# Key parts written to DRAM once, clears and weights spread over the first layer's turns, stacks filled by VectorE, maxima seven steps ahead

## The diff under test

- Each of the three parts of the keys is written to DRAM once for each half of the heads (6 writes a row instead of 12), and the stacks are read back in three pieces each (RUNS) instead of one.
- The clears of the routed buffer are cut so that each piece covers a row's share of every expert's area, two pieces in each of turns 1 to 8 instead of four in each of turns 0 to 3; a row's sends wait for that row's pieces. The weights of the experts and of the last network, four loads ahead of the turns before, become ten loads, two in each of turns 0 to 4, behind the turn's key writes.
- Rows 4 and 5 are chosen each by itself; the turns in which rows are sent change, and for rows 0, 1 and 3 the tiles are sent around the next row's power operation.
- The stacks for keys and values are filled with ones by VectorE, one in each of six blocks, instead of by GpSimd.
- The maxima run seven steps ahead instead of five, and the steps of the work beside them move; GpSimd copies a row's values after that row's layer input instead of before.

```diff
--- before
+++ after
@@ -91,7 +91,9 @@
     NB = 2 * B * S // P + E - 1
     PARTS = [(0, 2), (1, 1), (2, 0), (0, 1), (1, 0), (0, 0)]
+    RUNS = [(0, 3, 0), (3, 2, 1), (5, 1, 2)]
     SETS = 4
     MASKROW = len(PARTS) * DK
     MAXROW = MASKROW + 1
@@ -103,18 +105,19 @@
     STEPS = len(TILES)
     UNITS = PAIRS * QT
     assert UNITS == STEPS
-    LEAD = 5
-    OT_AT, ONT_AT, WO_AT, MT_AT = (1, 2), 4, 5, 12
+    LEAD = 7
+    OT_AT, ONT_AT, WO_AT, MT_AT = (1, 3), 5, 7, 11
     def query_steps(t):
-        return (1, 3, 5) if t < -1 else (7, 10, 14)
-    BATCHES = [(0, 2), (2, 4), (4, 6), (6, 7), (7, 8)]
+        return (1, 3, 5) if t < -1 else (5, 9, 13)
+    BATCHES = [(0, 2), (2, 4), (4, 5), (5, 6), (6, 7), (7, 8)]
     CHOSEN_AT = {last + 3: k for k, (_, last) in enumerate(BATCHES[:-1])}
-    SENT_AT = {5: [0], 6: [1], 7: [2], 8: [3], 9: [4], 10: [5, 6]}
+    SENT_FIRST = {6: 0, 7: 1, 8: 3}
+    SENT_LAST = {7: 2, 8: 4, 9: 5, 10: 6}
     UB, YB, PB = 4, 4, 3
     with ExitStack() as stack:
...
@@ -460,21 +463,23 @@
             sp.wait_ge(pads_set, 1)
             sp.dma_start(gb_pad[0:1, :], gate_b.rearrange("(a d) -> a d", a=1)).then_inc(biases_in, 16)
             sp.dma_start(b2_pad[0:1, :], f_b2.rearrange("(a d) -> a d", a=1)).then_inc(biases_in, 16)
-            for dst, src in ((ew1[:], e_w1.rearrange("e c h -> c e h")),
-                             (ew2[:], e_w2.rearrange("e (j p) c -> p e j c", p=P)), (fw1[:], f_w1),
-                             (fw2[:], f_w2.rearrange("(j p) c -> p j c", p=P))):
-                sp.dma_start(dst, src).then_inc(late_in, 16)
+            late = [(ew1[:, e:e + 2], e_w1[e:e + 2].rearrange("e c h -> c e h")) for e in range(0, E, 2)]
+            late += [(ew2[:, e:e + 2], e_w2[e:e + 2].rearrange("e (j p) c -> p e j c", p=P)) for e in range(0, E, 2)]
+            late += [(fw1[:], f_w1), (fw2[:], f_w2.rearrange("(j p) c -> p j c", p=P))]
             def clear(z):
                 if z == 0:
                     sp.wait_ge(zeros_set, 1)
-                rows = E * ROOM // ZCHUNKS
-                sp.dma_start(xs[z * rows:(z + 1) * rows].rearrange("(p r) d -> p (r d)", p=P), zeros)\
-                  .then_inc(xs_cleared, 16)
+                sp.dma_start(xs.rearrange("(e z p r) d -> z e p (r d)", e=E, z=ZCHUNKS, p=P // E)[z], zeros)\
+                  .then_inc(xs_cleared[z // 2], 16)
             def key_stack(b, o):
-                sp.dma_start(ksts[b % SETS][64 * o:64 * o + MASKROW].rearrange("p g k -> p (g k)"), kd[b, o])\
-                  .then_inc(kst_in[b % SETS].sem, 16)
+                for r, n, slot in RUNS:
+                    row = 64 * o + DK * r
+                    sp.dma_start(ksts[b % SETS][row:row + DK * n].rearrange("p g k -> p (g k)"),
+                                 kd[b, o, DK * slot:DK * (slot + n)]).then_inc(kst_in[b % SETS].sem, 16)
             def mask_row(tile, o, src, cols):
                 row = 64 * o + MASKROW
@@ -486,21 +491,22 @@
                     load_x(t + 2)
                 if 2 <= t < B - 1:
                     load_ctx(t + 1)
-                if t < ZTURNS:
-                    for z in range(t * ZCHUNKS // ZTURNS, (t + 1) * ZCHUNKS // ZTURNS):
+                if r0 is not None:
+                    sp.wait_ge(*k_low.upto(r0))
+                    for slot in range(3):
+                        for o in range(2):
+                            sp.dma_start(kd[r0, o, DK * slot:DK * (slot + 1)].rearrange("d (g k) -> (d g) k", k=K),
+                                         kparts[r0 % 2][64 * o:64 * (o + 1), slot])\
+                              .then_inc(kd_written[r0 % 2].sem, 16)
+                    for dst, src in late[2 * t:2 * (t + 1)]:
+                        sp.dma_start(dst, src).then_inc(late_in, 16)
+                if 1 <= t <= B:
+                    for z in range(2 * (t - 1), 2 * t):
                         clear(z)
-                if t == 6:
-                    sp.wait_ge(xs_cleared, 16 * ZCHUNKS)
-                    for qst in qsts:
+                if t == B + 1:
+                    for qst in qsts[1:]:
                         for o in range(2):
                             mask_row(qst, o, onerow, S)
-                if r0 is not None:
-                    sp.wait_ge(*k_low.upto(r0))
-                    for r, (_, kp) in enumerate(PARTS):
-                        for o in range(2):
-                            sp.dma_start(kd[r0, o, DK * r:DK * (r + 1)].rearrange("d (g k) -> (d g) k", k=K),
-                                         kparts[r0 % 2][64 * o:64 * (o + 1), 2 - kp])\
-                              .then_inc(kd_written[r0 % 2].sem, 16)
             def block_in(n):
@@ -527,6 +533,11 @@
                     if o == 0:
                         sp.wait_ge(stacks_set, b + 1)
                     key_stack(b, o)
+                if n == 28:
+                    for r in range(B):
+                        sp.wait_ge(xs_cleared[r], 16 * 2)
+                    for o in range(2):
+                        mask_row(qsts[0], o, onerow, S)
                 if n == 29:
                     sp.wait_ge(colmask_ready, 1)
                 if 29 <= n < 29 + 2 * SETS:
@@ -596,12 +607,14 @@
                 link(pool.tensor_tensor(vrms[:], vrms[:], eps[:, 1], ALU.add))
                 pool.tensor_tensor(rrms[:], vrms[:], neghalf[:], ALU.pow).then_inc(rms_ready.sem, 1)
-            def send(r):
+            def send(r, tiles=range(QT)):
                 pool.wait_ge(*slots_ready.upto(next(k for k, (_, last) in enumerate(BATCHES) if r < last)))
-                for i in range(r * QT, (r + 1) * QT):
+                pool.wait_ge(xs_cleared[r], 16 * 2)
+                for i in tiles:
                     for a in range(2):
-                        pool.indirect_dma_start(xs, bass.IndirectOffsetOnAxis(ap=slot_i[:, a, i:i + 1], axis=0),
-                                                um_all[:, i], None).then_inc(routed.sem, 16)
+                        pool.indirect_dma_start(
+                            xs, bass.IndirectOffsetOnAxis(ap=slot_i[:, a, r * QT + i:r * QT + i + 1], axis=0),
+                            um_all[:, r * QT + i], None).then_inc(routed.sem, 16)
             input_scales(0)
             for e in range(E):
@@ -626,8 +639,12 @@
             base(0)
             for t in TURNS0:
                 r0, _, _, r3 = stages0(t)
+                if t in SENT_FIRST:
+                    send(SENT_FIRST[t], (0,))
                 if r3 is not None:
                     power("x1", r3).then_inc(rstd_ready["x1"].sem, 1)
+                if t in SENT_FIRST:
+                    send(SENT_FIRST[t], (1,))
                 if r0 is not None:
                     if r0 + 1 < B:
                         input_scales(r0 + 1)
@@ -636,18 +653,12 @@
                         .then_inc(k_low.sem, 1)
                     if r0 + 1 < B:
                         base(r0 + 1)
-                for r in SENT_AT.get(t, []):
-                    if r == 0:
-                        pool.wait_ge(xs_cleared, 16 * ZCHUNKS)
-                    send(r)
+                if t in SENT_LAST:
+                    send(SENT_LAST[t])
             send(B - 1)
             pool.wait_ge(gap_ready, 1)
             pool.tensor_tensor(ed[:], euler[:], top2[:, :, 0], ALU.pow).then_inc(ed_ready, 1)
             pool.wait_ge(*routed.upto(2 * NT - 1))
-            for kst in ksts:
-                pool.memset(kst[:], 1.0).then_inc(stacks_set, 1)
-            for v in vsts:
-                pool.memset(v[:], 1.0).then_inc(stacks_set, 1)
             def values(b):
                 pool.tensor_copy(vsts[b % 2][:, :, :, 0:DK], v_all[:, b].rearrange("p k (h d) -> p k h d", d=DK))\
@@ -709,12 +720,13 @@
             for t in TURNS1:
                 b, f, c = stages1(t)
+                if c is not None and c >= 2:
+                    add_experts(c)
+                    layer_input(c)
                 if 1 <= t < B - 1:
                     pool.wait_ge(*ov.filled((t - 1, GROUPS - 1)))
                     values(t + 1)
                 if c is not None and c >= 2:
-                    add_experts(c)
-                    layer_input(c)
                     if c + 2 < B:
                         pool.wait_ge(*x2_ready.upto(c))
                         gather(c + 2)
...
@@ -832,14 +844,14 @@
                     if f is not None:
                         if m == 0:
                             raw_out(f, GROUPS - 1)
-                        if m == ONT_AT:
+                        if m == ONT_AT + 1:
                             a.wait_ge(*misc.filled(("onT", f)))
                             copy(onT[:], misc.slot(("onT", f))[:, 0:S]).then_inc(misc.free(("onT", f)), 1)
                     if 0 <= t + 1 < B and m == MT_AT:
                         a.wait_ge(*misc.filled(("mT", t + 1)))
                         copy(mrows[:], misc.slot(("mT", t + 1)).bitcast(BF16)[0:6 * PAIRS, 0:S])\
                             .then_inc(misc.free(("mT", t + 1)), 1)
```

(21 more changed lines are left out.)

## The computation

```python
x = x + L0_xattn(layernorm(x), ctx)   # one head; keys: own tokens (causal) and ctx; output mixed by a gate
x = x + L0_ffn(layernorm(x))          # 8 experts 128->512->128 with gelu, the top 2 of each token, softmax weights
x = x + L1_xattn(layernorm(x), ctx)   # 16 heads of 8, keys and values from ctx, a mask, output projection
x = x + L1_ffn(layernorm(x))          # 128->512->128, values rounded to 2**-8, piecewise linear gelu
```

## The kernel as it stood

| | before |
|---|---|
| time, median of 3 runs | 612.71 us (612.08 to 613.64) |
| profiled execution | 614.3 us, span 611.8 us |
| TensorE busy | 448.3 us (73%) |
| VectorE busy | 406.2 us (66%) |
| ScalarE busy | 289.5 us (47%) |
| GpSimd busy | 194.9 us (32%) |

### Its profile

One profiled execution on the slowest core, in us unless ns is written; L12 is line 12 of the kernel. 1 busy time (PEld: TensorE's weight loads), 2 busy tenths in 40 slices (PEclk: granted clock), 3 DMA queues, 4 the chain that ended last, 5 costly groups with the idle time before them and its releaser, 6 DMA issues.

```text
span 611.8 us, 10917 instructions
## 1 busy us (share of the span) xinstructions
PE 448.3 (73%) x3546; PEld 281.6 (46%) x3546; DVE 406.2 (66%) x984; ACT 289.5 (47%) x554; POOL 194.9 (32%) x321
## 2 busy tenths in 40 slices
PE   3966989871291999904989989889898885565554
PEld 2654766661191899901123333333343332454444
DVE  3744777855239263215988899998999502498993
ACT  1433444420260456600037777777777883452530
POOL 6423337447339000045473444624200000001100
PEclk9978999986596899965558999999999897788976
DMA  6976653401220278112111122303210000000000
GB/s 200 350 227 225 222 136 88 111 24 43 70 68 23 66 138 175 52 50 59 36 29 27 33 54 48 79 20 80 50 33 3 3 3 1 0 9 19 17 9 17
DMA packets 44581, 44.36 MB, mean 73 GB/s; under 512 B 5855, under 2 KB 38254, under 8 KB 43758
## 3 DMA queue, kind: packets, MB, share of 16 engines
q1 hardware_dynamic: 42118, 39.28, 24.4%
q0 software_dynamic: 2048, 4.20, 2.4%
q10 hardware_dynamic: 360, 0.16, 0.1%
HBM read 19.80 MB, written 20.38 MB: 66 GB/s over the span
## 4 chain that ended last, share of the span: by engine, by line
PE 35%; DVE 29%; SPq 12%; POOL 8%; issue 7%; ACT 5%; DMA 2%; POOLq 0%; ACTq 0%; DVEq 0%
DVE mx L1124 12%; PE ps L1404 6%; SPq L501 6%; PE ps L1417 5%; PE ps L1516 5%; PE ps L1457 4%; POOL routed_dram L603 4%; ACT pT L815 3%; DVE wa L1102 2%; PE ps L1441 2%; SPq L466 2%; PE ps L1552 2%; SPq L472 2%; POOL rstd_x L588 2%; PE ps L1561 2%
## 5 line engine op out<-in xcount | busy, mean ns | idle before, releaser
L1124 DVE TENSOR_REDUCE mx<-ps 128x1 f32<-128x512 f32 x256 | 160.4, 684 | 15.4 <-PE ps L1441 13.2
L815 ACT ACTIVATE pT<-ps 128x512 f32<-128x512 f32 x256 | 139.1, 597 | 28.4 <-PE ps L1457 24.5
L1516 PE MATMUL ps<-pT,vst 128*32 128x256 f32 x1024 | 85.0, 405 | 2.5 <-ACT oraw L730 0.7
L1441 PE MATMUL ps<-kst,qst 49*128 49x512 bf16 x256 | 69.3, 424 | 5.3 <-DVE mx L1124 4.0
L587 POOL TENSOR_TENSOR veps_x<-mv_x,eps 128x2 f32<-128x2 f32 x32 | 6.2, 195 | 193.3 <-DVE mv_x L902 193.2
L1457 PE MATMUL ps<-qst,kst 52*128 52x256 bf16 x512 | 52.3, 280 | 10.0 <-ACT pT L815 9.3
L1404 PE MATMUL ps<-uTs,w1s 128*128 128x128 f32 x312 | 44.3, 288 | 15.6 <-DVE uTs L1111 15.6
L659 POOL DMA_INDIRECT yin<-expert_out_dram,comb_i x32 | 31.3, 978 | 74.3 <-issue 74.3
L1457 PEld LDWEIGHTS ps<-qst,kst 52*128 52x128 bf16 x512 | 16.9, 94 | 68.3 <-issue 64.8
L1404 PEld LDWEIGHTS ps<-uTs,w1s 128*128 128x128 f32 x312 | 40.4, 202 | 17.3 <-DVE uTs L1111 16.7
L800 ACT ACTIVATE hm<-ps 128x512 f32<-128x512 f32 x39 | 23.3, 597 | 51.5 <-PE ps L1404 51.5
(11 more groups left out here) (261 smaller groups left out, 857.1 us busy)
## 6 DMA issues: line engine op xcount, KB each, us to landing
routed_dram<-qst SPq DMA_DIRECT2D x16, 512.0 KB, 5.5
k_stack_dram<-kparts SPq DMA_DIRECT2D x96, 64.0 KB
kst<-k_stack_dram SPq DMA_DIRECT2D x16, 384.0 KB, 4.8
qst<-qparts SPq DMA_DIRECT2D x91, 32.0 KB
oraw<-routed_dram SPq DMA_DIRECT2D x39, 64.0 KB, 2.1
expert_out_dram<-oraw SPq DMA_DIRECT2D x39, 64.0 KB, 1.9
ctxn<-in_ctx_dram SPq DMA_DIRECT2D x8, 256.0 KB, 3.2
ew<-in_L_ffn_w_dram SPq DMA_DIRECT2D x1, 2048.0 KB, 10.0
```

Source lines behind the costliest of these rows:

```text
L815: a.activation(pT1[:, (t * STEPS + m) % PB, o].rearrange("p j s -> p (j s)"), sT.slot((t, m, o)), ACT.Exp, scale=scale1).then_inc(sT.free( ...
L1124: last = v.tensor_reduce(mx1[:, i, o, g:g + 1], s1.slot((r, n, o)), AX_X, ALU.max)
L1441: mm(s, qst[own, g, i * P:(i + 1) * P], kst[own, g], start=not masked, stop=True)\
L1516: last = mm(ov.slot((b, g))[32 * j:32 * j + 32], vsts[b % 2][:, k, 4 * g + j, :], pT1[:, (b * STEPS + m) % PB, j % 2, j // 2, :], start=(k ...
```

## On the chip

Change in run time: -0.88%.

The change is faster by 0.9%, a quarter of what was forecast: 608.91 us (median of 12 runs) against 613.88 us for the kernel before beside it (12 runs), ratio 0.9912, 95% interval 0.9882 to 0.9941. The profiled executions span 607.2 us after and 611.8 us before; that 4.6 us splits as follows, each mark read from the timelines; a block is counted to the start of the copy of its result (`oraw`).

What follows compares the result with a forecast made beforehand. It took SyncE's queue to bound the first layer, a stalled VectorE operation the experts, and nearly full VectorE and TensorE the second layer. Terms 6 - 2 + 12 + 4 = 20 us won gave 593 us, range 583 to 603.

Steps and rivals of the forecast that it cites:

- first layer: 14 to 100 us: halving key writes and spreading weights takes SyncE's queue off the path; 6 of 11.7 idle us won.
- routing: Sends of chosen rows: rows 2, 4 and half of 3 now go ahead of the next turn's power; 2 us lost.
- experts: Fills on VectorE end a 14.77 us stall; six fills of at most 2.7 us give back about 3; net 12 won.
- second layer: VectorE and TensorE nearly full; two more steps of lead win 0.7 us in each of six turns, 4 us.

## Afterwards

### Why the prediction was right in direction and wrong in size

The forecast was 593 us, from four terms: 6 us won in the first layer, 2 lost in the routing, 12 won at the experts, 4 won in the second layer. The measured time is 608.91 us, outside the range of 583 to 603. By the marks of the timelines the four terms were 7.7 won, 6.3 lost, 5.5 lost and 8.8 won.

- **Main cause of the outcome.** The change is only 0.9% faster because in the experts the fills on VectorE gave back 13.8 us and later blocks, above all by the added reads of the key stacks, 7.7, more than the 16 us that the removed stall had won (from block 3 to block 10 the kernel before took 29.3 us, where seven blocks of 1.9 take 13.3). The new sends gave back most of what the first layer had won, 6.3 of 7.7 us. What is left is the 8.8 us of the second layer. With that layer's old order put back alone (lead, the steps beside it, GpSimd's order) the kernel took 617.37 us, ratio 1.0041 (1.0011 to 1.007) to the kernel before. So the direction came out right by some luck: the first three terms, forecast to win 16 us, lost 4.1, and the term that was forecast smallest of the gains carried it.
- **Experts: the step that failed.** "Net 12 us won" became 5.5 us lost. The stall did go: the one VectorE operation that had lasted 14.84 us beside GpSimd's fills takes 0.16 us. What failed is the overlap of the fills with VectorE's other work. The forecast priced a fill at 2.7 us at most, by a pass of 1024 float32 elements that takes 0.69 us, and let only 3 us of six fills show. Four of them take 3.47 us and two 1.77, 17.4 us in all, and each stands between two copies that TensorE waits for, where VectorE is idle for some 1.3 us of a block's 1.9. So six blocks that would take 11.4 us took 25.2: 13.8 us given back. With the fills on GpSimd again, directly behind its sends, and the small operations on VectorE moved behind the fills, the blocks took 11.4 us and the kernel 595.26 us (ratio 0.9691, 0.9639 to 0.9743).
- **A term left out.** The forecast counted the key writes that were saved and not the reads that were added: three loads for each half stack instead of one, 24 instead of 8 beside the expert blocks. In the second half of the experts SyncE's round of issues for two blocks grew from 3.77 to 4.63 us and more, where the blocks allow 3.8, and blocks 26 to 37 took 30.4 us instead of 22.6. With one load for each half stack they took 24.9 us and the kernel 602.67 us; with three loads of equal size 30.1 us and 607.47 us, so it is the number of loads and not the uneven sizes. The remaining 2.3 us lie where two mask rows were moved into the same stretch; no run put those back. The parts do not simply add: with the fills back on GpSimd these blocks took 31.5 us, and with the old sends 32.2.
- **First layer.** Right in sign and nearly in size: SyncE's queue left the path, and by the turn in which the last row enters the kernel was 7.7 us ahead (6 forecast). Which of the halved writes, the spread weights and the later clears won it, no run separates. What holds this stretch now, by the chain, are ctx loads that land 11 to 12 us after issue; no run took that wait away.
- **Routing.** Right in sign, mis-sized: 2 us forecast, 6.3 us lost by the timelines, between that turn and the first expert block. With the old choosing and sending put back block 0 came 7.8 us earlier and the kernel took 602.09 us (ratio 0.9797, 0.9728 to 0.9867). Sends placed ahead of the next turn's power operation, and waiting for places of their own turn, delay that turn: 2.5 us in one turn and 5.1 us in the next. The forecast took it as new that rows 2 and 4 are sent in the turn that chooses them; in the kernel before they were sent so too, in turns 7 and 9. New is above all that turn 8 also chooses a row (row 4) and sends it.
- **Second layer.** Right in sign, half the size: 4 us forecast, 8.8 measured. The forecast took VectorE and TensorE, 92% and 91% busy, for nearly full and allowed 0.7 us a turn; a turn fell by 1.5 us, from 25.2 to 23.7. In 50 us VectorE's maxima waited for TensorE for 3.2 us before and 1.1 after, and TensorE's wait for the layer input from GpSimd, 1.4 us before, is gone. The run that put the old order back brought all of it back at once; how much the two more steps of lead won alone is not shown.

### What to carry to other kernels

Work moved to an engine with idle time still costs most of its length (here 13.8 of 17.4 us) when it stands in the order of that engine between two operations that another engine waits for: look at the idle time that the engine has in one pass of the loop (here some 1.3 us of 1.9), not at the busy share. Count the issues that a change adds to a DMA queue as carefully as those that it saves, in the stage in which they fall (here two more loads a round turned 3.77 us into 4.63). When one short operation shows a length of many microseconds, find what it collides with and move that operation; here this, with the fills left on GpSimd, gave 595.26 us, and moving the fills to VectorE 608.91 us.

### What the hardware showed that was not expected

- A fill of 128 x 4096 bf16 took 3.47 us on VectorE and 3.50 us on GpSimd, one of 128 x 2048 float32 1.77 us on VectorE and 1.79 us on GpSimd: 0.85 to 0.88 ns for an element, of either type and on either engine. The Trainium skill's page "VectorE: DVE Perf Modes" says, under "Zero memsets can be issued as uint32 (trn2)", that a memset takes one cycle for each element whatever the type; the trace agrees that the type makes next to no difference (0.85 ns for bf16, 0.86 ns for float32 on VectorE).
- A VectorE operation of 16 elements a partition, SBUF to SBUF, that met GpSimd's fills lasted 14.84 us, to the end of the last of them, while copies from PSUM ran beside the same fills at 0.29 us. The Trainium skill's page "SBUF — State Buffer", in the section "Who interferes with whom", says that a `tensor_scalar` of VectorE in a two-port mode and GpSimd contend, and that whichever issues first blocks the other for its whole instruction. The trace agrees that the operation (a `tensor_scalar`) was blocked, but here the wait outlasted five boundaries between GpSimd's instructions; in which mode the operation ran, no run shows.
- SyncE's issues alone bound a stretch: in the kernel after, SyncE waited for other engines for only 3.2 of the 65 us from 200 to 265, while blocks 26 to 37 took 30.4 us there instead of 22.6. Most issues took 0.35 to 0.43 us, and five of them with what lies between made a round of 3.77 us in the kernel before; seven made one of 4.63 us or more.
